# A pairwise field product: alternating couple order, four turned batches, two fields per load and a larger staging ring

### What does this kernel compute?

```
PAIRS = np.array(list(itertools.combinations(range(32), 2)))   # 496 pairs (i, j), i < j
# x: (2048, 32, 64) f32, W: (496, 64, 64) f32
xi = x[:, PAIRS[:, 0]]
xj = x[:, PAIRS[:, 1]]
out = jnp.einsum('bpe,pfe->bpf', xi, W) * xj                   # (2048, 496, 64) f32
```

### What does the change do?

Even tiles go through the steps from the smallest couple to the largest, odd tiles from the largest to the smallest; W is loaded smallest couples first. Every large couple is cut into two nearly equal steps, and a step of exactly 8 pairs stays in one bank. The next tile's four batches of couples are turned in four steps (14, 15, 19, 20), one each. Fields have four buffers, and after the first two tiles one load brings the fields of two tiles. The staging ring holds 342 pairs, with a place for each store in the two directions and a table of the stores that have to land first.

```diff
-LOOP = PAIRS // 2
-START = 28
+XBUFS = 4
...
-W_CHUNKS = [[0], [1], [2], [3], [4], [5], [6, 7], [8, 9], [10, 11, 12, 13, 14, 15]]
+W_CHUNKS = [[10, 11, 12, 13, 14, 15], [8, 9], [6, 7], [5], [4], [3], [2], [1], [0]]
...
 def split(n, own):
 
-    return [n] if n + own <= BANK else [n // 2, n // 2]
+    if n + own <= BANK:
+        return [n], (0, n)
+    if n == BANK:
+        return [n], (1, 0)
+    return [n // 2, n // 2], (1, n // 2)
...
-        _a = 8 if _q - 8 < HALF else (_q + 2) // 4 * 2
+        _a = (_q + 2) // 4 * 2
...
+ORDER = [list(range(NSTEP))[::-1], list(range(NSTEP))]
...
+STORE_ORDER = [list(range(len(STORES)))[::-1], list(range(len(STORES)))]
...
-PLACE_FREE = {0: [(5, False), (6, False)], 1: [(7, False)], 2: [(8, False)], 3: [(9, False)],
-              4: [(10, False), (0, True)], 6: [(1, True)], 7: [(2, True)], 8: [(3, True)], 10: [(4, True)]}
-FLIPS = {14: (0, 1), 20: (2, 3)}
...
+RING = 342
+PLACE = [{10: 0, 9: 28, 8: 66, 7: 120, 6: 153, 5: 190, 4: 231, 3: 276, 2: 0, 1: 53, 0: 110},
+         {0: 171, 1: 232, 2: 289, 3: 0, 4: 49, 5: 94, 6: 135, 7: 172, 8: 205, 9: 259, 10: 297}]
+PLACE_FREE = [{10: [(3, False)], 9: [(4, False)], 8: [(5, False)], 7: [(6, False)], 6: [(7, False)],
+               5: [(8, False)], 4: [(9, False)], 3: [(10, False)],
+               2: [(10, True), (9, True)], 1: [(8, True)], 0: [(7, True), (6, True)]},
+              {0: [(5, False), (4, False)], 1: [(3, False)], 3: [(2, False)], 4: [(1, False)], 5: [(0, False)],
+               6: [(0, True)], 8: [(1, True)], 9: [(2, True)]}]
+FLIP_STEPS = (14, 15, 19, 20)
...
+FLIP_AT = [sorted(o.index(k) for k in FLIP_STEPS) for o in ORDER]
...
+BATCH_ORDER = [list(range(BATCHES))[::-1], list(range(BATCHES))]
...
+def place(odd, pair):
+    m = next(k for k in range(M) if pair < first_pair(2 * k + 2) or k == M - 1)
+    c = STORE_OF[m]
+    return PLACE[odd][c] + pair - first_pair(2 * STORES[c][0])
...
-        x_sb = [sb(f"x_sb{k}", [P, N * E]) for k in range(2)]
+        x_sb = sb("x_sb", [P, XBUFS, N * E])
         left = [sb(f"left{k}", [P, M, P]) for k in range(2)]
-        staging = sb("staging", [P, LOOP * E])
+        staging = sb("staging", [P, RING * E])
...
+            tile(0, 0, 0, True, XBUFS)
+            with eng.Fori(0, TILES // XBUFS - 1) as i:
+                for k in range(1, XBUFS):
+                    tile(XBUFS * i + k, i, k, False, XBUFS)
+                tile(XBUFS * i + XBUFS, i + 1, 0, False, XBUFS)
+            for k in range(1, XBUFS):
+                tile(TILES - XBUFS + k, TILES // XBUFS - 1, k, False, XBUFS - 1 - k)
...
+            sp.dma_start(x_sb[:, 1, :], x_rows[P:2 * P, :]).then_inc(x_in[0], 16)
...
+                if buf % 2 == 0 and follow > 2:
+                    at = (buf + 2) % XBUFS
+                    sp.dma_start(x_sb[:, at:at + 2, :],
+                                 x_rows[bass.ds((t + 2) * P, 2 * P), :].rearrange("(c b) n -> b c n", b=P)
+                                 ).then_inc(x_in[at // 2], 16)
+                for c in STORE_ORDER[buf % 2]:
+                    couples = STORES[c]
                     a, b = first_pair(2 * couples[0]), first_pair(2 * couples[-1] + 2)
+                    at = PLACE[buf % 2][c]
+                    rows = out_rows[bass.ds(t * P, P), a * E:b * E]
+                    if c == 0 and not first:
+                        rows = out_rows[P:TILES * P, :][bass.ds((t - 1) * P, P), a * E:b * E]
+                    sp.wait_ge(drained, t * NSTEP + STORE_END[buf % 2][c] + 1)
+                    sp.dma_start(rows,
+                                 staging[:, at * E:(at + b - a) * E]).then_inc(stored[buf % 2][c], 16)
...
+                odd = buf % 2
+                w_seen, batches_seen = -1, 0
+                for at, k in enumerate(ORDER[odd]):
+                    pieces = STEPS[k]
+                    slot = (buf + at) % 2
+                    if not first or at >= 2:
+                        pe.wait_ge(drained, t * NSTEP + at - 1)
...
+                        banks, (own_bank, own_at) = split(n, own)
+                        size = banks[0]
+                        cuts = [(bank, half, col, size, a + bank * size)
+                                for bank in range(len(banks)) for half in range(2) if size]
+                        if own:
+                            if size and own_bank < len(banks):
+                                k0 = 2 * own_bank
+                                cuts[k0] = (own_bank, 0, col, size + 1, a + own_bank * size)
+                            else:
+                                cuts.append((own_bank, 0, col + own_at, 1, a + n))
+                        for bank, half, c, pairs, w_at in cuts:
+                            rows = slice(half * E, (half + 1) * E)
+                            w_col = (w_start(m) + w_at) * E
+                            done = nc.tensor.matmul(products[slot][:, bank, half, c * E:(c + pairs) * E],
+                                                    left[odd][rows, m, :], w_sb[rows, w_col:w_col + pairs * E],
+                                                    start=True, stop=True)
...
+                    if at in FLIP_AT[odd] and follow > 0:
+                        n = FLIP_AT[odd].index(at)
+                        if n == 0:
+                            wait_x(pe, turn + 1 if buf == XBUFS - 1 else turn, (buf + 1) % XBUFS, False)
+                        flip(1 - odd, (buf + 1) % XBUFS, n, flip_bank(slot))
...
+                        if STORE_OF[m] not in begun:
+                            begun.add(STORE_OF[m])
+                            for c, same in PLACE_FREE[odd].get(STORE_OF[m], ()):
+                                if same:
+                                    dve.wait_ge(stored[odd][c], 16 * (2 * turn + buf // 2 + 1))
+                                elif not first:
+                                    dve.wait_ge(stored[1 - odd][c], 16 * (2 * turn + (buf + 1) // 2))
```

### What did one profiled run look like?

One profiled execution on the slowest core, in us unless ns is written; L12 is line 12 of the kernel. 1 busy time (PEld: TensorE's weight loads), 2 busy tenths in 40 slices (PEclk: granted clock), 3 DMA queues, 4 the chain that ended last, 5 costly groups with the idle time before them and its releaser, 6 DMA issues.

```text
span 688.5 us, 7937 instructions
## 1 busy us (share of the span) xinstructions
PE 551.3 (80%) x2784; PEld 258.5 (38%) x2784; DVE 583.1 (85%) x624; ACT 35.8 (5%) x65; POOL 0.7 (0%) x6
## 2 busy tenths in 40 slices
PE   5678788787878888788787888878888787887874
PEld 3233343333434343343343434334343433433332
DVE  3588889888898888989888898888989888898886
ACT  2000010000001000010000100000010000100000
POOL 0000000000000000000000000000000000000000
PEclk9989999999999999999999999999999999999999
DMA  8999999999999999999999999999999999999998
GB/s 361 411 431 430 423 428 423 427 410 427 401 430 424 403 427 397 430 421 408 426 401 425 413 416 421 407 424 399 428 422 410 425 397 431 415 411 418 382 422 368
DMA packets 28952, 285.33 MB, mean 414 GB/s; under 512 B 3216, under 2 KB 3216, under 8 KB 6160
## 3 DMA queue, kind: packets, MB, share of 16 engines
q1 hardware_dynamic: 28944, 285.23, 99.4%
HBM read 25.17 MB, written 260.05 MB: 414 GB/s over the span
## 4 chain that ended last, share of the span: by engine, by line
PE 36%; DMA 22%; issue 21%; DVE 20%; DVEq 1%; SPq 0%
PE products L226 31%; DMA out<-staging 21%; DVE staging L268 16%; PE products L188 5%; DVE staging L271 4%; DMA x_sb<-x 1%; DVEq L252 1%; SPq L149 0%; DVEq L94 0%
## 5 line engine op out<-in xcount | busy, mean ns | idle before, releaser
L268 DVE TENSOR_TENSOR staging<-products,x_sb 128x1024 f32<-128x1024 f32 (+7 forms) x368 | 565.0, 1543 | 99.2 <-PE products L226 88.9
L226 PE MATMUL products<-w_sb,left 64*128 64x384 f32 (+4 forms) x2528 | 519.1, 524 | 124.5 <-DVE staging L271 97.1
L226 PEld LDWEIGHTS products<-w_sb,left 64*128 64x128 f32 x2528 | 229.5, 186 | 396.2 <-DVE staging L271 203.4
L167 ACT COPY left<-products 128x512 f32<-128x512 f32 x64 | 34.6, 589 | 603.0 <-PE products L188 603.0
L271 DVE TENSOR_TENSOR staging<-products,x_sb 128x64 f32<-128x64 f32 x256 | 53.2, 213 | 0.0
L188 PE MATMUL products<-ident,x_sb 128*128 128x128 f32 x256 | 36.4, 289 | 5.8 <-DMA x_sb<-x 5.8
L188 PEld LDWEIGHTS products<-ident,x_sb 128*128 128x128 f32 x256 | 29.0, 146 | 26.8 <-issue 26.8
L167 ACT ACT_TABLE_LOAD x1 | 1.3, 1283 | 0.8 <-PEq L301 0.8
L160 POOL TENSOR_SCALAR_AFFINE_SELECT ident<-ident 128x128 f32<-128x128 f32 x1 | 0.3, 294 | 0.1
L158 POOL MEMSET ident<- 128x128 f32 x1 | 0.2, 205 | 0.3 <-POOLq L301 0.3
L301 POOL MEMSET const-bfloat16-1.0<- 128x1 bf16 x1 | 0.1, 102 | 0.0
## 6 DMA issues: line engine op xcount, KB each, us to landing
out<-staging SPq DMA_DIRECT2D x16, 1952.0 KB, 9.7
out<-staging SPq DMA_DIRECT2D x16, 1824.0 KB, 10.0
out<-staging SPq DMA_DIRECT2D x16, 1728.0 KB, 8.8
out<-staging SPq DMA_DIRECT2D x16, 1696.0 KB, 10.4
out<-staging SPq DMA_DIRECT2D x16, 1568.0 KB, 10.5
out<-staging SPq DMA_DIRECT2D x16, 1440.0 KB, 10.0
out<-staging SPq DMA_DIRECT2D x16, 1312.0 KB, 9.5
out<-staging SPq DMA_DIRECT2D x16, 1216.0 KB, 9.0
```

Source lines behind the costliest of these rows:

```text
L167: nc.scalar.copy(left[buf][:, b * BATCH:(b + 1) * BATCH, :].rearrange("p m b -> p (m b)"), bank).then_inc(left_set, 1)
L226: done = nc.tensor.matmul(products[slot][:, bank, half, at * E:(at + size_here) * E], left[buf][rows, m, :], w_sb[rows, col:col + size_her ...
L268: done = nc.vector.tensor_tensor(dst, products[slot][:, 0:len(banks), :, at * E:(at + size) * E], right, ALU.mult)
```

### How long did it take before?

| | |
|---|---|
| time, median of 3 (lowest to highest) | 690.19 us (689.65 to 690.5) |
| profiled execution | 690.52 us, span 688.5 us |
| VectorE busy | 583.1 us (85%) |
| TensorE busy, products and turning | 551.3 us (80%) |
| ScalarE busy | 35.8 us (5%) |
| bytes moved | 285.33 MB, 414 GB/s over the span |
| chain that ended last | TensorE 36%, DMA 22%, "issue" 21%, VectorE 20% |

### Faster or slower?

Change in run time: +0.42%.

The changed kernel takes 693.48 us (692.76 to 694.37) against 690.19 us: the ratio is 1.0042, with a 95% interval of 1.0031 to 1.0053. It is slower by 3.3 us, where 15 us less were forecast. The profiled execution took 693.48 us, its span 691.6 us.

What follows compares the result with a forecast made beforehand. Transfers were taken to bound the kernel almost everywhere, with a queue never empty but thin once per tile. 285.23 MB at 430 GB/s (663 us), plus 4 us uncovered and 8 us for field loads and stock running out, gave 675 us, between 668 and 685.

Steps and rivals of the forecast that it cites:

- one pipe at 430 GB/s: Whole run: all 285.23 MB carried at 430 GB/s, giving 663 us.
- 4 us of uncovered time: Whole span: the 0.6% that no packet covers adds 4 us.
- two windows well supplied with stores: Inside one tile, while the middle couples are stored: 435 and 428 GB/s, with about their mean taken as 430.
- 8 us for loads and gaps: Half a microsecond in each of 16 tiles, for field loads and a stock of stores that runs out.
- the ring loosens the hold on arithmetic: Staging ring: 342 pairs instead of half a tile let a stock of stores cover each tile's thin stretch.
- The rival named in the forecast: Arithmetic sets 41.6 us a tile; each turn of direction adds a quarter microsecond, 4 us in all; chance of slower 0.08.
- its 694 us: The kernel's total time if arithmetic sets the pace and turns add stops: 694 us.

### Why was the prediction wrong?

In short: the slowest of the 16 DMA engines kept its pace of 41.6 us a tile, so the steady part of the run gave no time, and the first tile lost 3.8 us. The forecast took the 16 engines as one pipe at 430 GB/s, and it never followed the new order through the first tile.

**The measured loss is the first tile.** The forecast took the change to act in the middle of the run and gave start and end together only 4 us of uncovered time, as before. The new order turns the second tile's fields in the third step of the first tile, while their load still stood behind all of the weights W: it was issued at 6.05 us and landed 22.12 us later, and TensorE stopped for 16.2 us. After W the transfers then had little to carry: from 30 to 47.5 us they moved 2.5 us x (352 + 370 + 136 + 374 + 265 + 442 + 382) GB/s = 5.80 MB, which takes 13.7 us at 425, so 3.8 us were lost. With this load alone issued behind the first part of W the kernel took 689.71 us instead of 693.48, 3.8 us less, and was level with the 690.27 us of the kernel before timed beside it. That is why the changed kernel is slower and not merely level.

**The sum, term by term.** The forecast divided 285.23 MB by 430 GB/s, the rate of two windows well supplied with stores, and added 8 us for loads and gaps: 671 us. With the larger ring the windows without a field load do run at 429, and 20 us with a load of two tiles' fields run at 405, which costs (429 - 405)/429 x 20 = 1.1 us for two tiles, or some 9 us in all: these terms were about right. The middle as a whole ran at 422 GB/s, by which the bytes take 676 us, 5 more than forecast; at the 418 of the kernel before they take 682.4. The term that failed is the 4 us for uncovered time: what is left of the measured time beside the bytes at the middle's rate is 693.48 - 675.9 = 17.6 us. In the kernel before it was already 690.19 - 682.4 = 7.8 us.

**What the middle gained was given back at the end.** The forecast treated the 16 DMA engines as one pipe, whose time is bytes over rate. They don't finish together. From 680 to 690 us the changed kernel moved 2 us x (375 + 104 + 47 + 29 + 26) GB/s = 1.16 MB, the work of 2.8 us at 422: 7.2 us lost in these 10, and the end is at 691.6. For the last 5 us or so the share was that of one engine, at 26 to 29 GB/s. The kernel before still had 401 GB/s from 684 to 686 us and ended at 688.5. By the sixteen landings that each store leaves in the trace, the last came 2.5 to 4 us after the eighth in the kernel before, tile after tile, and 0.5 us at the end; in the changed kernel the distance grew from 2.1 us at 170 us to 5 at 280, 7.3 at 440 and 9.1 at 680. The Trainium skill, "DMA: Bandwidth & Descriptors", section "Why a DMA increments its semaphore by 16 and not by 1", says that the engines of one DMA "finish independently, and the semaphore counts them"; this trace agrees, with those 9.1 us between the eighth and the last.

The same landings tell what the middle was worth. From the last store of the fourth tile to that of the fourteenth, a tile took, in us:

| | by the eighth landing | by the last landing |
|---|---|---|
| kernel before | 41.58 | 41.54 |
| changed kernel | 40.89 | 41.56 |
| changed kernel, early load | 40.90 | 41.50 |

The change took 0.7 us a tile off the eighth landing and nothing off the last, and a kernel ends with the last. The landings don't name their engines; but in the changed kernel the gap between the last and the one before never closes after 226 us, so there it is most likely one engine throughout. An estimate from these rows: a tile writes 260.05/16 = 16.25 MB and loads 1.05; an engine that carries a sixteenth of it in 41.56 us moves 26.0 GB/s, about what the one engine moves alone at the end, and 16 times that is 416 GB/s, the rate of the kernel before over its middle tiles. So as long as the last engine has an equal share and that pace, more stock in the queue can't shorten the steady part, and 430 GB/s was out of reach.

**Why the lead goes with the tail.** The ring of 342 pairs lets the arithmetic work ahead: the last instruction of VectorE began at 674.80 us instead of 682.00, and a store of couple 0, the largest, took 17.1 us from issue to landing instead of 9.7. That the ring loosens the hold on arithmetic was right. But in the kernel before the hold of the smaller ring, where a place is written again only after all landings of its store, had also kept the eighth and the last engine together, both at 41.6 us a tile; with the stock the faster ones run ahead. Moving one wait, so that the vector engine waited at every second turn for the store of couples 8 and 9 to land, shrank the tail to about 2 us, but the middle fell from 421 to 409 GB/s and the time rose from 689.71 to 702.05 us. So in the alternating order, where two stretches of small couples meet at each of those turns, taking the stock away there costs more than the tail.

**The sum as it came out:** 6.5 us gained by the rate of the middle (682.4 less 675.9) and 9.8 lost at the two ends (17.6 less 7.8), which is the 3.3 us measured. Of the 9.8, 3.8 are the first tile, shown by a run with that one edit. The other 6 are the tail, read from the windows and the landings; that it pays back the middle's gain is read from the landings, and why one engine is slower is open.

**What does not explain it.** The rival named in the forecast, arithmetic that sets the pace and a new stop at each turn, did not happen: arithmetic ended 7 us earlier than before. That its 694 us lie next to the 693.48 measured is chance. Writing out the loop gave 1.2 us to the changed kernel and 1.9 us to the kernel before (688.34 us), and left most of the tail (6.7 us between the eighth and the last landing), so the repeated loop is not its cause. Nor are the fetches of instructions, which the trace lists among the DMA packets: between 227 and 556 us the changed kernel has none, and the distance grew from 3.9 to 7.6 us. With one store in four tiles sent as 120 and 8 rows, to take work from one engine, the kernel took 697.62 us instead of 689.71; the rate fell to 352 to 389 GB/s around the four splits, so this run mostly shows what a split costs. The four split stores counted 28 packets more, 7 each. The Trainium skill, in the same section of "DMA: Bandwidth & Descriptors", says that a DMA takes the largest number of engines up to 16 that divides its rows, here the lowest-numbered ones; by that rule a store of 120 rows runs on 15 and one of 8 rows on 8, and the trace agrees so far as 15 + 8 - 16 is 7. The last landing still came 8.8 us after the eighth, so the late engine is not simply the one left out by that rule. Which one it is and what slows it is not settled. Nor was the ring tried by itself, or the two-tile load.

With the early load and the loop written out together the changed kernel took 687.58 us, 0.8 us below the kernel before with its loop written out: apart from its start, the change is worth next to nothing in total time.

### What carries over to other kernels?

When work is moved earlier within a tile (here the turning of the next tile's fields), follow the first tile by itself: what the steady state has ready a tile ahead has to be loaded there first, so put that load in front of whatever isn't needed as soon.

Where transfers are busy throughout, take the rate from a whole period, loads included, and ask which of the 16 engines sets that period: if the last landing of the stores recurs at the same pace as the tile, the slowest engine may be the limit, and feeding all of them better won't move it. Don't count on a larger stock of stores to shorten the run by all that it smooths: look at the last microseconds, where a DMA share of one sixteenth shows that the total is set by the engine that fell behind.

### What did the runs show of the hardware that was not expected?

- One DMA engine of 16 ended some 5 us after all the others, at 26 to 29 GB/s. The last landing kept 41.5 to 41.6 us a tile whether the queue was deep or shallow, while the eighth went from 41.58 to 40.89. The distance between them grew while the queue was deep (2.1 to 9.1 us) and stayed mostly at 1 to 3 us where a wait let the queue run low, at 42.2 us a tile.
- A DMA share near 1.0 does not mean full rate: 20 us with a field load show a share of 1.01 at 405 GB/s, and 20 us without show 1.01 at 429. The share counts the time of packets, which lengthen.
- Four stores cut into 120 and 8 rows cost 7.9 us, where some 1 us had been reckoned from the length of their packets. The rate fell at once around each split (352 GB/s against 432 in the 8 us around the first) at a share of 1.0: packets of 8,448 bytes, 319 ns in the middle, took up to 1.46 us there, and at most 0.73 us without the split.
